# Fixed gelu and y buffers, 1024-column bias and gelu, and a new order of products in a token-mixing block

**Profiler page.** One profiled execution on the slowest core, in us unless ns is written; L12 is line 12 of the kernel. 1 busy time (PEld: TensorE's weight loads), 2 busy tenths in 40 slices (PEclk: granted clock), 3 DMA queues, 4 the chain that ended last, 5 costly groups with the idle time before them and its releaser, 6 DMA issues.

```text
span 731.4 us, 13290 instructions
## 1 busy us (share of the span) xinstructions
PE 590.5 (81%) x4776; PEld 446.9 (61%) x4798; DVE 611.2 (84%) x1056; ACT 406.2 (56%) x703; POOL 345.3 (47%) x302
## 2 busy tenths in 40 slices
PE   0307468879999999899899899999999999999453
PEld 0205356648578587587587586687587577668221
DVE  6997498478898899899999998888898889888842
ACT  1608326153575665755755755755765666575442
POOL 3574792575695686776776865420121111111100
PEclk9999688889999999999999999999999999999876
DMA  6941011400101111111101101101001001100000
GB/s 224 410 199 30 1 43 37 167 15 16 40 20 30 30 30 29 29 29 29 29 20 38 21 22 45 20 26 44 15 16 30 19 12 29 29 10 6 15 15 12
DMA packets 29541, 34.31 MB, mean 47 GB/s; under 512 B 18004, under 2 KB 19412, under 8 KB 28604
## 3 DMA queue, kind: packets, MB, share of 16 engines
q1 hardware_dynamic: 29068, 30.63, 13.9%
q10 hardware_dynamic: 432, 3.15, 1.2%
HBM read 24.07 MB, written 10.96 MB: 48 GB/s over the span
## 4 chain that ended last, share of the span: by engine, by line
PE 49%; DVE 25%; issue 10%; ACT 2%; POOL 1%; DVEq 0%; POOLq 0%; ACTq 0%
PE bank L1066 18%; PE bank L1139 10%; PE bank L1080 8%; PE bank L1094 7%; DVE arena L878 3%; DVE small L883 3%; PE bank L1117 3%; DVE attn_work L798 2%; DVE arena L900 2%; DVE arena L812 2%; PE bank L973 2%; PE bank L1041 2%; DVE arena L868 1%; ACT arena L524 1%; PE bank L1006 1%
## 5 line engine op out<-in xcount | busy, mean ns | idle before, releaser
L1066 PEld LDWEIGHTS bank<-xT,wqkv_sb 128*128 128x128 f32 x2016 | 230.2, 193 | 9.7 <-issue 9.6
L1066 PE MATMUL bank<-xT,wqkv_sb 128*128 128x128 f32 x2016 | 230.7, 276 | 0.0
L399 POOL TENSOR_TENSOR small<-small 128x1 f32<-128x1 f32 x63 | 36.0, 571 | 245.9 <-DVE small L872 140.5
L1139 PE MATMUL bank<-wout_sb,arena 128*128 128x512 f32 x168 | 82.2, 634 | 19.5 <-DVE arena L812 19.5
L1080 PE MATMUL bank<-w2T,arena 128*128 128x512 bf16 x315 | 77.9, 390 | 7.4 <-ACT arena L524 6.3
L538 ACT ACTIVATE arena<-arena,small 128x1024 f32<-128x1024 f32 x42 | 49.9, 1234 | 58.9 <-DVE small L893 58.9
L854 DVE SCALAR_TENSOR_TENSOR arena<-bank,small,arena 128x512 f32<-128x512 f32 x84 | 61.9, 747 | 24.0 <-PE bank L1094 22.0
L1094 PE MATMUL bank<-w1T,arena 128*128 128x512 bf16 x335 | 79.8, 381 | 1.2 <-ACT arena L531 1.0
L551 ACT ACTIVATE arena<-arena,small 128x512 bf16<-128x512 f32 x84 | 59.6, 710 | 26.8 <-DVE small L861 26.8
L559 ACT ACTIVATE arena<-arena 128x512 f32<-128x512 f32 x84 | 52.7, 627 | 32.2 <-DVE arena L854 28.9
L792 DVE TENSOR_TENSOR_SCAN attn_work<-decay_pattern,attn_work 128x544 f32<-128x544 f32 x42 | 69.4, 1692 | 0.0
(11 more groups left out here) (148 smaller groups left out, 1039.5 us busy)
## 6 DMA issues: line engine op xcount, KB each, us to landing
arena<-in_L_ffn_w_dram SPq DMA_DIRECT2D x2, 4096.0 KB, 22.1
h_sb<-token_rows SPq DMA_DIRECT2D x21, 256.0 KB
out_dram<-arena SPq DMA_DIRECT2D x20, 256.0 KB
token_rows<-kst SPq DMA_DIRECT2D x16, 256.0 KB, 2.6
wqkv_sb<-in_L_attn_w_qkv_dram SPq DMA_DIRECT2D x1, 3072.0 KB, 25.0
token_rows<-in_txt_dram SPq DMA_DIRECT2D x1, 1232.0 KB
w1T<-in_x_dram SPq DMA_DIRECT2D x1, 1024.0 KB, 5.6
wout_sb<-in_L_attn_w_out_dram SPq DMA_DIRECT2D x1, 1024.0 KB, 19.1
```

Of the source, the lines that this page charges most:

```text
L1066: ins = nc.tensor.matmul(bank[:, f * P:(f + 1) * P], wqkv_sb[:, k, w0 + f * P:w0 + (f + 1) * P], xT[:, k, :], start=(k == 0), stop=(k == D ...
L1139: ins = nc.tensor.matmul(ps_o[:, :], outT[:, k * P:(k + 1) * P], wout_sb[:, k, :], start=(k == 0), stop=(k == DC - 1))
```

**Timings so far.**

| what | value |
|---|---|
| median of 3 runs | 730.66 us (730.37 to 732.08) |
| profiled execution, its own time | 733.14 us |
| span of its trace | 731.4 us |
| busy: TensorE matmul / VectorE / ScalarE / GpSimd | 590.5 / 611.2 / 406.2 / 345.3 us |
| mean granted TensorE clock | 0.953 of full speed |
| 96 projection matmuls of a step (L1066), in the chain | 10.72 us |
| 8 matmuls of a product (L1080 or L1094, two groups), in the chain | 1.74 us |
| bias and accumulation of 512 columns (L854), 84 of them | 747 ns each |
| gelu of 512 columns (L559), 84 of them | 627 ns each |
| y times rstd plus beta, 2048 columns (L878), 21 of them | 2346 ns each |
| copy of the transposed xn to xT (L501) in a late step | 0.57 us |
| small VectorE operations of one column (L824, L842, L836, L861) | 154 ns each |

**Reference program.**

```python
h = concatenate([tok(x), txt], axis=1)                 # 8 x 333 x 512
q, k, v = split(layernorm(h) @ w_qkv); q, k = elu(q)+1, elu(k)+1
S, Z = decay_scan(k * v), decay_scan(k)                # along the tokens
h = h + (q * S / clip(sum_per_head(q * Z), 1e-6)) @ w_out
f = quant8(layernorm(h)) @ ternary(w1).T + b1          # 512 -> 2048
y = layernorm(gelu(f)) * gamma + beta
out = h + quant8(y) @ ternary(w2).T + b2               # 2048 -> 512
```

**Modification.** The two alternating buffers become a fixed one for gelu and a fixed one for y. The two PSUM banks of the first product become one pair, and the bias and the gelu take 1024 columns at a time; the squares and the scaling by gamma take 2048. Several small operations are folded: the scale chains lose one link each, and the sums of variance and epsilon move from VectorE to GpSimd. On TensorE the third group of the second product moves ahead of groups 2 and 3 of the first product, and two of the four chunks of the k projection move ahead of the output product. On ScalarE the copy to xT moves ahead of the second gelu, and on VectorE the division moves ahead of the mean of the gelu.

```diff
-        ff = [arena[:, 0, 0:FF], arena[:, 0, FF:2 * FF]]
+        g_ff = arena[:, 0, 0:FF]
+        y_ff = arena[:, 0, FF:2 * FF]
...
+        pair = ctx.enter_context(nc.psum_tensor("bank_pair", [P, 2 * 512], f32))
...
+            def rstd_of(t, var, var_sem, ve, ve_sem, dst, dst_sem):      # GpSimd
+                pool.wait_ge(var_sem, t + 1)
+                nc.gpsimd.tensor_tensor(ve, var, eps, ADD).then_inc(ve_sem, 1)
+                rstd(t, ve, ve_sem, dst, dst_sem)
...
 ScalarE step
                 if has(s, 0):
-                    gelu(s, half, (0,))
+                    gelu(s, 0)
                 if has(s, 1) and has(s, 2):
                     carry(s + 1)
-                if has(s, 0):
-                    gelu(s, half, (1,))
                 if has(s, 1):
                     den_out(s + 1)
-                if has(s, 0):
-                    gelu(s, half, (2, 3))
-                    square3_of(s, half)
                 if has(s, 2):
                     xT_out(s + 2)
+                if has(s, 0):
+                    gelu(s, 1)
+                    square3_of(s)
+                if has(s, 2):
                     exps(s + 2, (0,))
...
 VectorE
-                V.tensor_scalar(am2, amx2, QUANT_EPS, None, MAX).then_inc(am2_ready, 1)
+                V.tensor_scalar(am2, amx2, QUANT_EPS, 1.0 / 127.0, MAX, MULT).then_inc(am2_ready, 1)
                 dve.wait_ge(am2_ready, t + 1)
-                V.reciprocal(ra2, am2).then_inc(ra2_ready, 1)
-                V.tensor_scalar(r1, am2, w_mean[:, 0:1], 1.0 / 127.0, MULT, MULT).then_inc(r1_ready, 1)
-                dve.wait_ge(ra2_ready, t + 1)
-                V.tensor_scalar(sc2, ra2, 127.0, None, MULT).then_inc(sc2_ready, 1)
+                V.reciprocal(sc2, am2).then_inc(sc2_ready, 1)
+                V.tensor_scalar(r1, am2, w_mean[:, 0:1], None, MULT).then_inc(r1_ready, 1)
...
-                for j in groups:
-                    dve.wait_ge(ff1_done, 4 * t + j + 1)
-                    V.scalar_tensor_tensor(ff[half][:, 512 * j:512 * j + 512], ps_f[j % 2][:, :], r1,
-                                           b1_bc[:, 512 * j:512 * j + 512], MULT, ADD).then_inc(gpre_ready, 1)
+                dve.wait_ge(ff1_done, 4 * t + 2 * g + 2)
+                part = slice(1024 * g, 1024 * g + 1024)
+                V.scalar_tensor_tensor(g_ff[:, part], pair[:, :], r1, b1_bc[:, part], MULT, ADD
+                                       ).then_inc(gpre_ready, 1)
...
-                for j in range(FG):
-                    part = ff[half][:, 512 * j:512 * j + 512]
-                    dve.wait_ge(squared3, 4 * t + j + 1)
-                    V.scalar_tensor_tensor(part, part, neg_mean3, gamma_bc[:, 512 * j:512 * j + 512], ADD, MULT
-                                           ).then_inc(yg_ready, 1)
+                wait_reuse(dve, z3_T, 2 * t)
+                V.scalar_tensor_tensor(y_ff, g_ff, neg_mean3, gamma_bc, ADD, MULT).then_inc(yg_ready, 1)
...
 VectorE step
                 if has(s, 0):
-                    bias1(s, half, (2, 3))
+                    bias1(s, 1)
                 if has(s, 2):
                     norm1_apply(s + 2, half)
                 if has(s, -1):
                     residual2(s - 1, 1 - half)
+                if has(s, 1):
+                    divide(s + 1)
                 if has(s, 0):
                     mean3(s)
-                if has(s, 1):
-                    divide(s + 1)
-                if has(s, 0):
-                    norm3(s, half)
+                    norm3(s)
                 if has(s, 1):
                     residual1(s + 1, 1 - half)
                 if has(s, 0):
-                    affine3(s, half)
+                    affine3(s)
...
 TensorE step, behind the denominators
+                if has(s, -1):
+                    second_product(s, (2,))
                 if has(s, 0):
                     first_product(s, (2, 3))
                 if has(s, -1):
-                    second_product(s, (2, 3))
+                    second_product(s, (3,))
...
                     ins.then_inc(spread_done, 1)
+                    if has(s, 2):
+                        project(s + 2, (("k", 0),), range(0, 2))
                     pe.wait_ge(outT_ready, s + 2)
...
                 if has(s, 2):
-                    project(s + 2, (("k", 0), ("q", 1), ("v", 2)))
+                    project(s + 2, (("k", 0),), range(2 if has(s, 1) else 0, DC))
+                    project(s + 2, (("q", 1), ("v", 2)))
```

**Predicted.** VectorE bounds about ten early steps (28.2 us), TensorE about ten late ones (25.9 us). At +1.8 and +1.0 us each, ten of each give 28 us, less some for overlapping waits: 753 us, range 738 to 765.

**After the run.** Slower: a run takes 6.5% more time than it did.

The kernel became slower: 778.68 us (median of 4 runs, 778.04 to 779.53) against 730.77 us for the kernel before beside it. The ratio is 1.0654, with a 95% interval of 1.0638 to 1.067. The forecast was 753 us with a range of 738 to 765, so the direction was right and the size was not: 48 us instead of 22.

What follows compares the result with a forecast made beforehand.

Steps and rivals of the forecast that it cites:

- The later output product: Behind the denominators: xn at D + 4.4, output product from 7.6, the VectorE operation behind it near 12.0, 2.4 us later.
- The early step: About ten early steps of 28.2 us, VectorE hardly resting: L878 2.4 us later, about 0.5 given back, so +1.8 us each.
- The part taken off for overlap: Ten early and ten late steps give 28 us; some was taken off for waits that overlap.
- The 0.5 us given back by short scale chains: Between L878 and the next denominators, the shortened scale chains give back about 0.5 us.
- The late step: About ten late steps of 25.9 us, following TensorE: TensorE alone loses 0.6, VectorE's loop about 1.0, so +1.0 us each.
- VectorE's loop: In a late step, VectorE's loop loses about 1.0 us, against 0.6 for TensorE alone.
- The other side: xn no later, k chunks fill the 1.8 us late-step gap, VectorE's savings count fully early: about 710 us; faster 0.08.

**Why the direction was right and the size was wrong.**

The main cause of the loss is that the output product (w_out) starts later behind the denominators, in two ways that weigh nearly the same. Two chunks of the k projection now stand ahead of it on TensorE: with them put back alone the kernel took 751.05 us instead of 778.68, 27.6 us less. Of these, 17.0 us went when eight unused matmuls per step kept TensorE's clock full, so they are a half clock that the move brings on; the rest, about 10, is the wait for the chunks at full clock. The other way is the bias of 1024 columns, which can start only when both of its groups of the first product are done, while the next two groups wait for the bias before them. With the k chunks and the second product put back, a bias in pieces of 512 took the kernel from 746.24 to 721.38 us, 24.9 us less; no run parts these two waits. The third group of the second product, moved ahead, cost 4.8 us. The rest of the change gained about 9 us: without these three moves the kernel took 721.38 us, 0.988 of the kernel before (0.985 to 0.992).

Point by point:

- **The later output product was sized rightly for full clock.** The forecast put xn, the normalised rows of a coming tile, 4.4 us behind the denominators, the output product at 7.6 and the VectorE operation behind it (y times rstd, plus beta) at 12.0, 2.4 us later than before. A late step of the changed kernel, with GpSimd done with the rows, shows 4.46, 7.83 and 12.07; the long bias took 1.28 us, put at 1.3. With eight unused matmuls put into TensorE's rest, so that its clock stayed full, an early step, one in which GpSimd still makes rows, shows 12.13.
- **The early step was mis-sized, and this is the step that failed.** The forecast was +1.8 us; measured were 28.13 us before and 32.35 after, +4.2 us, as means over nine steps. The stretch from the end of the denominators to that VectorE operation grew from 9.7 to 14.1 us there, instead of to 12.0. What the forecast left out is a consequence of the same k chunks. They are 1.79 us of TensorE work that used to run behind the output product, while VectorE went on to the next denominators. Moved ahead of it, they leave TensorE idle at the end of that stretch: it stood still ahead of the denominators for 1.68 to 2.61 us, where before it had been at most 1.07.
- **Behind that rest the granted clock fell to half.** In one such step it was 0.53 over 3.36 us, and eight matmuls took 3.57 us instead of 1.89, on the very path to the output product. With eight unused matmuls put into the rest, the clock was 1.00, the eight matmuls took 1.89 us, an early step 30.27 us, and the kernel 761.7 us: 17.0 us faster with more work. So the half clock is worth about 17 us of the 26 that the forecast missed, and it belongs to the k chunks: put ahead alone, in the kernel without the three moves, they brought a rest of 2.58 us, a clock of 0.50 and 746.63 us instead of 721.38. The Trainium skill, "TensorE: Matmul & The Clock Gate", section "HAM oscillation — how this bites in real kernels", tells of a kernel in which TensorE waits for a DMA, some 3 to 5 us, between its bursts of matmuls, and each burst starts at half clock. The trace agrees in kind, with VectorE in the place of the DMA and with shorter rests, 1.68 to 2.61 us.
- **The part taken off for overlap did not come.** The forecast's own sum was 28 us, and it took 6 off for waits that overlap, with no row for it. With the clock kept full by the unused matmuls the loss was 31.2 us (761.7 against 730.5), so the sum was near, and the 6 us are most of what is left of the miss.
- **The 0.5 us given back by short scale chains came only in part in the early steps.** From the VectorE operation behind the output product to the end of the next denominators it is 18.4 us before and 18.2 after, as means over nine steps, so 0.2 came. Two VectorE operations on that stretch grew, as the lines of the early steps show (columns: busy us, mean ns; L830 and L845 before are L834 and L846 after):

```profile
L845 DVE TENSOR_SCALAR arena<-arena,small 128x512 f32<-128x512 f32 x9 | 8.5, 947 | 0.3
L830 DVE TENSOR_SCALAR arena<-arena,small 128x512 f32<-128x512 f32 x9 | 7.8, 865 | 0.0
```

```profile
L846 DVE TENSOR_SCALAR arena<-arena,small 128x512 f32<-128x512 f32 x8 | 10.0, 1251 | 0.0
L834 DVE TENSOR_SCALAR arena<-arena,small 128x512 f32<-128x512 f32 x8 | 9.3, 1157 | 0.0
```

  Together they take 0.60 us longer per step. In a late step of the changed kernel, where GpSimd is free, the same two take 0.54 and 0.49 us; in the early step they run while GpSimd makes the coming rows. The Trainium skill, "SBUF — State Buffer", section "SBUF: two separate sides", says that GpSimd and some VectorE operations, those in a two-port mode or with two inputs in SBUF, lock a pair of ports against each other for a whole instruction. The longer times would fit it, but no run shows whether these two operations take that pair, and no run leaves GpSimd's work out, so the cause stays open.
- **The late step came out nearly as sized:** +1.25 us (25.86 to 27.11) against +1.0. Almost all of it comes with the long bias: with the old order on TensorE a late step takes 25.70 us with the bias in pieces of 512, and 26.92 with it in pieces of 1024. The forecast's reason, VectorE's loop, was only part of it; the chain of a late step also runs through ScalarE's scaling of y and its copy of the transposed y (1.23 and 1.04 us in one step).
- **The other side, that the k chunks fill TensorE's gap ahead of the output product, was wrong even where xn was early.** That gap was put at 1.8 us; the trace of the kernel before has 0.96, as TensorE waited for the divided attention output. With the old bias and order, the chunks ahead made early steps 3.0 us longer and late ones 0.15.

**What to carry to other kernels.**

In a loop where two engines wait on each other in turn, ask of each piece of work not whether the engine has a gap, but which wait it hides: work moved from behind a product that another engine waits for to ahead of it is paid in that wait, and leaves a hole where it stood. When the hole is on TensorE, look at the granted clock right behind it: here eight matmuls cost 3.57 us there instead of 1.89. A larger vector operation that reads what a product writes saves some time of its own (here one bias of 1.28 us in place of two of 0.75), but loses the overlap with the product's second half; here that cost 25 us for 42 operations saved on VectorE.

**What the runs showed that was not expected.**

Adding eight unused matmuls per early step made the changed kernel 17.0 us faster, since TensorE then stayed at full clock. In the changed kernel the half clock came behind nine rests of 1.68 to 2.61 us; in one step a rest of 1.66 us was followed by full clock, as were rests up to 1.07 us in the early steps before the change.

A long rest was not the only thing that half clock came behind. In the changed kernel with the k chunks put back, one late step lost 1.7 us in its output product, which took 5.40 us instead of 3.70 at a clock of 0.52. The rests ahead of it in that step were 0.63, 0.97 and 0.78 us, the same as in another late step whose product ran at full speed. What brought that stretch on stays open.
